# Moving the evacuation of MLP layer 0 behind two square roots in ScalarE's order

### What is the reference?

```python
def _L2_gnn_ref(nodes, edges, senders, receivers, ...):
    sender_features = nodes[senders]
    msg_in = jnp.concatenate([sender_features, edges], axis=-1)
    messages = msg_in @ W_message
    agg = jax.ops.segment_sum(messages, receivers, num_segments=total_nodes)
    h = _layer_norm(jax.nn.relu(agg) + nodes, ln_aggr_scale, ln_aggr_bias)
    nodes_out = _relu_mlp_skip(h, [mlp_W0, mlp_W1, mlp_W2], [mlp_b0, mlp_b1, mlp_b2])
    return _layer_norm(nodes + nodes_out, ln_out_scale, ln_out_bias)
...
h = jnp.maximum(_layernorm(x, axis=-1), 0.0)
x = x + _L2_gnn_ref(h, edge_attr_64, src, dst, ...)
h = jnp.maximum(_layernorm(x, axis=-1), 0.0)
x = x + _L3_gnn_ref(h, L3_gnn_W_self, L3_gnn_W_neigh, src, dst)   # keeps the top 32 of each row of h @ W_neigh
```

### Which lines change?

In ScalarE's part of a step, the evacuation of MLP layer 0 for tile n-2 moves from before to after the two square roots: that of the inner norm (tile n-1) and the first of the outer norm (tile n-3). The order on the other engines, the semaphores and the work stay as they are.

```diff
                 if within(n, 0):
                     edge_copy(n)
-                if within(n, 2):
-                    mlp(n - 2, 0)
                 if within(n, 1):
                     inner_deviation(n - 1)
                 if within(n, 3):
                     outer_deviation(n - 3, 0)
+                if within(n, 2):
+                    mlp(n - 2, 0)
                 if within(n, 4):
                     transpose_out(n - 4)
```

### What does the profiler show before the change?

How to read it: one execution, slowest core, us unless ns; L and a number is a source line. 1 busy time by engine, 2 the same in 40 slices (tenths; PEclk the granted TensorE clock), 3 DMA queues, 4 the chain that set the end, 5 groups by cost and what they waited for, 6 DMA issues and landing times.

```text
span 1867.7 us, 47392 instructions
## 1 busy us (share of the span) xinstructions
PE 1685.1 (90%) x11659; PEld 1285.6 (69%) x11660; DVE 1084.0 (58%) x3183; ACT 754.5 (40%) x2194; POOL 365.7 (20%) x982
## 2 busy tenths in 40 slices
PE   2999989999984599999999799999989999996996
PEld 1555555555552477786888688888878888874885
DVE  5888878888878422222333566666653777776111
ACT  0988888888984111111111122222213444441000
POOL 0555555555552300000000000000001121110000
PEclk8999999999997799999999899999999999997998
DMA  1545445354447256663333455656542222220444
GB/s 43 155 146 165 129 129 177 110 162 129 129 129 225 79 169 174 175 175 106 125 128 131 127 166 167 172 165 174 158 121 78 84 78 73 73 72 20 157 143 154
DMA packets 302401, 246.05 MB, mean 132 GB/s; under 512 B 144042, under 2 KB 286182, under 8 KB 302310
## 3 DMA queue, kind: packets, MB, share of 16 engines
q1 hardware_dynamic: 302310, 245.19, 44.1%
HBM read 138.17 MB, written 99.31 MB: 127 GB/s over the span
## 4 chain that ended last, share of the span: by engine, by line
issue 60%; PE 27%; DVE 5%; ACT 2%; POOL 2%; DVEq 1%; ACTq 1%; SPq 0%; POOLq 0%; DMA 0%
PE ps L1271 18%; PE ps L1321 7%; POOL work L601 2%; ACT front L622 2%; DVE front L879 1%; ACT work L616 1%; DVE front L877 1%; PE ps L1256 0%; DVE work L1000 0%; ACTq L350 0%; DVE arena L1011 0%; ACTq L359 0%; DVE arena L808 0%; PE ps L1478 0%; ACTq L622 0%
## 5 line engine op out<-in xcount | busy, mean ns | idle before, releaser
L1321 PE MATMUL ps<-arena 128*128 128x256 f16 (+1 forms) x5000 | 603.1, 274 | 49.6 <-POOL arena L591 40.0
L1321 PEld LDWEIGHTS ps<-arena 128*128 128x128 f16 x5000 | 487.8, 98 | 145.6 <-issue 77.7
L1271 PE MATMUL ps<-front 128*128 128x400 bf16 x2580 | 482.5, 341 | 23.8 <-ACT front L622 20.4
L622 ACT ACTIVATE front<-front 128x128 bf16<-128x128 bf16 x1290 | 408.5, 390 | 57.4 <-issue 33.0
L1271 PEld LDWEIGHTS ps<-front 128*128 128x128 bf16 x2580 | 242.6, 99 | 195.2 <-ACT front L622 29.5
L1315 PE MATMUL ps<-arena 128*128 128x256 f32 x1250 | 280.6, 381 | 0.0
L579 POOL TENSOR_SCALAR front<-front,w_col 128x128 bf16<-128x128 bf16 x645 | 246.2, 388 | 165.3 <-DVE front L877 159.6
L1315 PEld LDWEIGHTS ps<-arena 128*128 128x128 f32 x1250 | 237.1, 191 | 31.6
L879 DVE TENSOR_SCALAR front<-iota,off_g,front 128x400 bf16<-128x400 f16 x645 | 253.7, 393 | 0.0
L601 POOL TENSOR_TENSOR work<-work 128x256 f32<-128x256 f32 x75 | 54.5, 726 | 1013.3 <-ACT work L742 1013.3
L877 DVE TENSOR_SCALAR front<-iota,front 128x128 bf16<-128x128 f16 x645 | 163.1, 253 | 91.3 <-PE ps L1271 70.3
(11 more groups left out here) (189 smaller groups left out, 1561.4 us busy)
## 6 DMA issues: line engine op xcount, KB each, us to landing
arena<-turned_blocks SPq DMA_DIRECT2D x75, 800.0 KB, 4.3
wgt_blocks<-arena SPq DMA_DIRECT2D x25, 1600.0 KB, 8.5
arena<-wgt_blocks SPq DMA_DIRECT2D x25, 1600.0 KB, 8.3
cnt_blocks<-work SPq DMA_DIRECT2D x25, 800.0 KB, 4.2
turned_blocks<-arena SPq DMA_DIRECT2D x25, 800.0 KB, 3.5
e_raw<-edge_features_padded SPq DMA_DIRECT2D x25, 576.0 KB, 7.8
edge_features_padded<-in_edge_attr SPq DMA_DIRECT2D x24, 512.0 KB, 9.6
out<-arena SPq DMA_DIRECT2D x24, 128.0 KB
```

What stands on the lines that cost most here:

```text
L622: m = act.activation(part_of(u, O_SW + a * P, P), part_of(u, O_S, P), ACT.Copy, scale=one(col[:, c, :], t))
L1271: return pe.matmul(out_, left, right, start=False, stop=True, skip_group_check=True)
L1321: m = pe.matmul(agg[par][:, 0:wide], BLK16[par][:, b * P:(b + 1) * P], ZH[zin(i)][:, b * ZW + part * D:b * ZW + part * D + wide], start=(b ...
```

### How long did it take before?

| what | value |
|---|---|
| time, median of 3 runs | 1867.87 us (1867.35 to 1869.53) |
| the profiled execution | 1869.53 us, span in the trace 1867.7 us |
| busy over the span | PE 1685.1 us (90%), DVE 1084.0 us (58%), ACT 754.5 us (40%), POOL 365.7 us (20%) |
| mean granted TensorE clock | 0.955 |
| the MLP's products, L1456 | 600 matmuls, 80.7 us, from 1415.1 to 1691.8 us |
| the MLP's evacuations, L742 | 150, 46.9 us |
| the MLP's sums, L601 | 75, 54.5 us |

### What was predicted before the run?

TensorE's in-order stream was taken as the bound in tiles 5 to 24. The sum was 1867.9 + 36 (20 tiles x 1.8) + 4 (two drain steps) = 1908 us, range 1896 to 1920.

### Did it help?

Run time went up by 2.6%.

The changed kernel takes 1917.38 us (1915.09 to 1918.48) against 1868.36 us (1867.35 to 1869.53) of the kernel before: the ratio is 1.0261, 95% interval 1.0243 to 1.0279, so it is 2.6% or some 49 us slower. The profiled execution took 1919.31 us, its span is 1917.4 us.

A forecast was written before the change was run, and what follows sets the result against it.

The forecast's parts named there:

- The bound and the path: TensorE, tiles 5 to 24: busy 50.00 of 50 us; its in-order stream stops the aggregation behind a late operand.
- The main cause: ScalarE: layer 0's evacuation, behind the outer root waiting for VectorE's variance (1552.45 us), can start only at 1552.68 us.
- The price of a full step: TensorE at MLP layer 1: 1.63 us delay plus 0.15 to 0.2 hand-over, about 1.8 us per tile, 20 tiles.
- The way to no slowdown: VectorE's variance moves ahead, TensorE's 0.68 us slack covers the move, time stays at 1868 us; chance of same 0.03.
- The steps at the ends: Drain steps 25 and 26: evacuation, sum and layer 1 behind the root, 2 us each; tiles 3 and 4 lose little.
- The clock: Granted clock: stalls in every tile might lower it for part of the stage, widening the range upward; no size given.

### Why was the prediction right, and what its sum left out?

**The bound and the path: right.** The prediction said that TensorE's in-order stream bounds this stage, and that an MLP operand that comes after its place in the stream stops the aggregation behind it. The changed kernel's TensorE sits idle for 1.50 to 1.56 us in each full step (tiles 5 to 24) ahead of MLP layer 1, waiting for GpSimd's sum. With layer 1 put three aggregation blocks later in TensorE's order, and the late operand left as it was, the kernel took 1897.1 instead of 1917.4 us.

**The main cause: right.** It is the wait of the outer norm's square root for VectorE's variance, which ScalarE has to sit out before it may evacuate MLP layer 0. In the changed kernel the product of layer 0 is over at 1569.82 us, the variance only at 1571.93, the evacuation starts at 1572.16. With this root's wait taken away and the order kept (its input a constant) the kernel took 1872.5 us against 1870.7 us for the kernel before on that chip, a ratio of 1.0012 [1.0003, 1.0022] where the change has 1.0261. In its trace the stage kept 5 of the changed kernel's 48 us. With the evacuation behind the inner root only it took 1868.1 us, ratio 0.9988 [0.9977, 0.9999]: that root waits as well, but is served early enough.

**The price of a full step: right, with one of its two terms by luck.** The prediction had layer 0's sum ready 1.63 us after TensorE would have wanted it, and added 0.15 to 0.2 us for the hand-over to TensorE, which made 1.8 us. The rows it read don't show that hand-over. A full step went from 11.40 us to between 13.16 and 13.24 us, so by 1.79 us, and 20 x 1.79 = 36 us were measured where 36 us were forecast. In the step shown the sum is over 6.68 us behind the step's start, where TensorE took it at 5.07 us before, so it is 1.61 us late; the hand-over takes 0.06 us (1573.57 to 1573.63), and a further 0.10 us lies in layer 1's products, which take 1.16 us behind the stall instead of 1.06. So the first term was right, and the second had the right size for another reason. The slack was the difference of two rows (the sum ready at 1551.79, its taker at 1552.47), and it was real: a delay of about 0.5 us was free, and one of 0.7 us showed as 0.14 to 0.2 us in a step.

**The way to no slowdown: didn't happen.** It needed VectorE's variance to come earlier. VectorE's chain from the message rows to the variance took 3.71 us after and 3.72 us before, although the inner root no longer stood behind the evacuation. The chain begins with the message rows, and they came no sooner.

**The steps at the ends: a little low.** The prediction gave the two draining steps (25 and 26) 2 us each, an estimate that no row shows, and steps 3 and 4 nearly nothing. Measured were 3.4 us in step 25, 2.2 us in all that followed, and 0.9 us in steps 3 and 4 together: 6.5 us instead of 4. A part of step 25 is the clock's: its mean was 0.75 there, against 1.00 before. It was 0.86 in two other traces in which this step has the same instructions in the same order (one with unused matmuls in the steps 0 to 24, one with layer 1 three blocks later), and there the step was only 1.9 and 2.1 us longer than before. The 2.2 us are uncertain: the same stretch was 0.3 us shorter to 1.6 us longer than before in the four other traces with this order and this wait.

**The clock: the term that the sum left out.** The prediction named a lower clock as what might widen the range upward, and put no price on it; the forecast was 1908 us, the time 1917.4. In the profile five of the 20 full steps took 14.80 to 14.87 us, 1.65 us more than the others, with the granted clock at 0.50 (1.2 GHz) behind the stall and 1.00 (2.4 GHz) otherwise; 5 x 1.65 = 8 us is most of the gap, and the lower clock in step 25 adds to it. In the kernel before, TensorE was busy for all of the time there and no step differed. The stall lets the clock fall: with 12 unused matmuls (1.47 us) put into it in steps 5 to 24, and layer 1 as late as ever, no step of the profile was long and four executions took 1908.9 to 1911.3 us, median 1910.0. The changed kernel on the same chip took 1915.9 to 1919.7 us, median 1917.1, and its profile had six long steps. One result stands against taking that as a sure cure: with the same matmuls in the steps 0 to 24, on another chip, the profiled execution had no long step and took 1911.9 us, but three others took 1916.3 to 1917.1 us at a lower mean clock (0.955 to 0.957 against 0.959). Why isn't known. The Trainium skill ("TensorE: Matmul & The Clock Gate", section "A second HAM failure mode: psum-queue depth-cycling") says that short idle times of TensorE between groups of matmuls, coming often enough, make its clock swing between the two levels; this case agrees, with stalls of 1.5 us in every step and a drop in every third or fourth of them. With the stall cut to some 0.9 us (layer 1 three blocks later) the profile showed no drop in the 20 full steps. What decides which step gets the drop isn't settled by these runs.

### What carries over to other kernels?

An engine that works in order passes on every wait: before an instruction that a bottleneck needs is moved behind another, look not at how long the other takes (0.2 us of ScalarE's time here) but at when what it waits for arrives, and compare that with the slack between the operand and its taker on the bottleneck. Here the delay beyond the slack was paid in full in every step, at the bottleneck's place in its own order. Either side can be moved to get some of it back: the evacuation ahead of the outer root gave back all of it, layer 1 three blocks later 20 us. If the stall returns in every step of a TensorE-bound loop that ran at full clock, allow for the clock on top: here stalls of 1.5 us brought 8 us beside 36, and stalls of 0.9 us none in the one profile taken.

### What was new about the hardware?

The granted clock fell to 0.50 in 5 and 6 of 20 steps in two profiles of the changed kernel, although TensorE was idle for only 1.5 us in 13.2 and busy for 44 of 50 us. In the first of the two, each fall came within 0.4 us of the end of a stall. Filling 1.47 us of each stall with products that nobody reads kept it at 1.00 in the profile and made the kernel 7 us faster (1910.0 against 1917.1 us, four executions each on one chip). With the same products in the steps 0 to 24, on another chip, three of four executions took 1916.3 to 1917.1 us, and why they didn't gain isn't known.
